# Recurrent loop of a graph network: separate semaphores for two scalings, and the order of paired waits at the high and low parts

**Profile.** One profiled execution on the slowest core, in us unless ns is written; L12 is line 12 of the kernel. 1 busy time (PEld: TensorE's weight loads), 2 busy tenths in 40 slices (PEclk: granted clock), 3 DMA queues, 4 the chain that ended last, 5 costly groups with the idle time before them and its releaser, 6 DMA issues. The chain is left out here.

```text
span 3578.1 us, 125215 instructions
## 1 busy us (share of the span) xinstructions
PE 2875.1 (80%) x44164; PEld 2050.7 (57%) x44164; DVE 2063.7 (58%) x11491; ACT 1153.5 (32%) x5313; POOL 994.7 (28%) x1406
## 2 busy tenths in 40 slices
PE   8799688888887888888676698459997978997985
PEld 6555577777777777777533333235554644554653
DVE  4477666666666666666554454315665554664562
ACT  0133344444444444444322233101114631112651
POOL 0265000000000000000074000008873527782530
PEclk9899555555555555555588655686778986776997
DMA  0233000000000000000053000003331223331210
GB/s 11 85 104 90 1 0 0 0 0 0 0 0 0 0 0 0 0 0 0 13 154 91 18 1 12 12 30 91 91 83 37 60 61 90 90 92 30 60 41 8
DMA packets 121110, 130.09 MB, mean 36 GB/s; under 512 B 74403, under 2 KB 93015, under 8 KB 120551
## 3 DMA queue, kind: packets, MB, share of 16 engines
q0 software_dynamic: 87040, 87.83, 9.1%
q1 hardware_dynamic: 31714, 37.24, 3.4%
q10 hardware_dynamic: 2306, 4.41, 0.3%
HBM read 124.83 MB, written 3.84 MB: 36 GB/s over the span
## 5 line engine op out<-in xcount | busy, mean ns | idle before, releaser
L813 POOL COPY l_h_all<-lstm_state 128x2 f32 x632 | 119.0, 188 | 1293.1 <-DVE lstm_state L801 1293.1
L678 PE MATMUL lstm_ps_a<-lstm_hi_b,lstm_w_rec 128*128 128x1 f16 x3792 | 202.6, 169 | 265.2 <-DVE lstm_hi_b L789 265.2
L678 PEld LDWEIGHTS lstm_ps_a<-lstm_hi_b,lstm_w_rec 128*128 128x128 f16 x3792 | 150.9, 107 | 317.0 <-DVE lstm_hi_b L789 317.0
L730 ACT ACTIVATE lstm_acted_b<-lstm_ps_b 128x3 f32<-128x3 f32 x632 | 109.5, 173 | 669.2 <-PE lstm_ps_b L686 669.2
L768 DVE SCALAR_TENSOR_TENSOR lstm_terms_b<-lstm_acted_b 128x2 f32<-128x2 f32 x632 | 102.0, 161 | 348.1 <-ACT lstm_acted_b L730 348.1
L1692 POOL DMA_INDIRECT mess_rows<-table,mess_index x170 | 216.1, 1271 | 240.3 <-DVE mess_index L1780 224.9
L1403 POOL DMA_INDIRECT scores_left<-table,scores_index x170 | 212.3, 1249 | 190.8 <-DVE scores_index L1491 149.0
L1405 POOL DMA_INDIRECT scores_right<-table_r,scores_index x170 | 209.1, 1230 | 51.8 <-issue 39.3
L1471 ACT ACTIVATE scores_fifth<-scores_z 125x256 f32<-125x256 f32 x170 | 65.4, 385 | 466.4 <-PE scores_z L1418 466.4
L1712 PE MATMUL mess_low<-mem_dst_hot,mess_parts 125*128 (+1 forms) x680 | 205.4, 384 | 0.0
L678 PE MATMUL lstm_ps_b<-lstm_hi_az,lstm_w_rec 128*128 128x1 f16 x3792 | 199.5, 168 | 0.0
(11 more groups left out here) (396 smaller groups left out, 9661.4 us busy)
## 6 DMA issues: line engine op xcount, KB each, us to landing
gin_attr<-edge_attr SPq DMA_DIRECT2D x85, 125.0 KB
sums_dst_row<-dst_row SPq DMA_DIRECT2D x17, 312.5 KB, 3.5
sums_prev_row<-prev_row SPq DMA_DIRECT2D x17, 312.5 KB, 4.4
scores_attr<-small_attr_t SPq DMA_DIRECT2D x170, 15.6 KB, 2.6
scores_left<-table,scores_index POOLq DMA_INDIRECT x170, 4.2
scores_right<-table_r,scores_index POOLq DMA_INDIRECT x170, 3.8
mess_rows<-table,mess_index POOLq DMA_INDIRECT x170, 4.1
sums_rows<-x_table,sums_index POOLq DMA_INDIRECT x85
```

The costliest lines, as they stand in the source:

```text
L678: ins = pe.matmul(out[:, at:at + 1], w_rec[:, k, part, m:m + P], hi_of[k], start=False, stop=False, skip_group_check=True)
L730: act.activation(acted_b[:, 0:3, 0], ps_b[:, par, 0:3 * BL].rearrange("p (g s) -> p g s", g=3)[:, :, s], ACT.Tanh, scale=0.5 / G_SCALE).th ...
L813: pool.tensor_copy(mem.h_all[:, :, bass.ds(t + u, 1)].rearrange("p k one -> p (k one)"), state[:, u, 0:3:2]).then_inc(h_kept, 1)
```

**Timings so far.**

| what | value |
|---|---|
| median of 3 executions | 3567.6 us (3567.31 to 3577.88) |
| profiled execution, its own time | 3579.85 us |
| span of its profile | 3578.1 us |
| mean granted TensorE clock | 0.677 |
| busy: TensorE matmul, VectorE, ScalarE, GpSimd | 80%, 58%, 32%, 28% |
| first and last high part of a (line 797) | 389.2 and 1756.7 us |

**Task.**

```python
def lstm_unbatched(x, Wih, Whh, bih, bhh):
    H = Whh.shape[1]
    xW = x @ Wih.T + (bih + bhh)
    def step(carry, xt):
        h, c = carry
        gates = xt + h @ Whh.T
        i, f, g, o = jnp.split(gates, 4)
        c = jax.nn.sigmoid(f) * c + jax.nn.sigmoid(i) * jnp.tanh(g)
        h = jax.nn.sigmoid(o) * jnp.tanh(c)
        return ((h, c), h)
    init = (jnp.zeros((H,), x.dtype), jnp.zeros((H,), x.dtype))
    _, hs = jax.lax.scan(step, init, xW)
    return hs

agg = jax.ops.segment_sum(x[src], dst, num_segments=N_NODES)
h = jax.nn.relu(agg @ W_gcn.T + b_gcn)
z = lstm_unbatched(h, Wih_e, Whh_e, bih_e, bhh_e)     # 10 wide
out = lstm_unbatched(z, Wih_d, Whh_d, bih_d, bhh_d)   # 256 wide
```

**Modification.** Line 642 makes one more semaphore, `oa_hi_scaled`. The scaling that feeds the high part of a counts on it, and the other scaling keeps `oa_scaled`, so that both are waited for at `n` (`t + u + 1`) in place of `2 * t + (2 * u + 1)` and `2 * t + (2 * u + 2)`. At three VectorE instructions that have two waits ahead of them (high part of b, high part of a, low part of a) the two waits change places. Instructions, operands and their order stay.

```diff
-        h_kept = ph.sem("h_kept")
+        h_kept, oa_hi_scaled = ph.sem("h_kept"), ph.sem("oa_hi_scaled")
...
+                    dve.wait_ge(b_tanh_c, n)
                     dve.wait_ge(ob_scaled, n)
-                    dve.wait_ge(b_tanh_c, n)
                     dve.tensor_tensor(hi_b[:, even:even + 1], o_b[:], tanh_b[:], ALU.mult).then_inc(b_hi, 1)
                     dve.wait_ge(oa_acted, n)
                     dve.scalar_tensor_tensor(out=o_hi[:], in0=acted_oa[:], scalar=1.0, in1=o_factor[:],
-                                             op0=ALU.add, op1=ALU.mult).then_inc(oa_scaled, 1)
+                                             op0=ALU.add, op1=ALU.mult).then_inc(oa_hi_scaled, 1)
                     dve.tensor_tensor(state[:, u, 2:3], o_b[:], tanh_b[:], ALU.mult).then_inc(b_state, 1)
                     dve.tensor_scalar(o_az[:], acted_oa[:], 1.0, H_SCALE / 2, ALU.add, ALU.mult).then_inc(oa_scaled, 1)
-                    dve.wait_ge(oa_scaled, 2 * t + (2 * u + 1))
                     dve.wait_ge(a_tanh_c, n)
+                    dve.wait_ge(oa_hi_scaled, n)
                     dve.tensor_tensor(hi_az[:, even, :], o_hi[:], tanh_az[:], ALU.mult).then_inc(a_hi, 1)
                     dve.wait_ge(b_state, n)
                     dve.tensor_tensor(lo_b[:, even:even + 1], state[:, u, 2:3], hi_b[:, even:even + 1], ALU.subtract).then_inc(b_lo, 1)
-                    dve.wait_ge(oa_scaled, 2 * t + (2 * u + 2))
+                    dve.wait_ge(oa_scaled, n)
                     dve.tensor_tensor(state[:, u, 0:2], o_az[:], tanh_az[:], ALU.mult).then_inc(a_state, 1)
+                    dve.wait_ge(a_state, n)
                     dve.wait_ge(a_hi, n + 1)
-                    dve.wait_ge(a_state, n)
                     dve.tensor_tensor(lo_az[:, (u + 1) % UL, :], state[:, u, 0:2], hi_az[:, even, :], ALU.subtract).then_inc(a_lo, 1)
```

**Forecast.** It took a chain of hand-overs with no engine full as the bound; 0.06 - 0.03 = 0.03 us a step, up to 0.10 where the tanh is last, 0.05 on average, times 632 is about 32 us: 3536 us, between 3500 and 3568.

**Outcome.** About level: a run takes 0.23% more time than it did.

The changed kernel takes 3576.91 us (median of 10 executions, 3574.08 to 3584.8) where the kernel before, run beside it, takes 3570.63 us (10 executions, 3563.33 to 3577.88): 1.0023 of the time before, with a 95% interval of 1.0013 to 1.0034. It is a little slower.

What follows compares the result with a forecast made beforehand.

Steps and rivals of the forecast that it cites:

- The loop is a chain in which the low part of a ends the step: Whole loop: hand-overs, 2.16 us a step, no engine full; a's low part ends the step, about 0.08 us before TensorE limits.
- The wait written first is quick, the one written second costs 0.06 us: VectorE instructions with two waits: one wait hands over in 0.04 us; the wait written second, ending last, adds 0.06 us.
- the detour: VectorE instructions with two waits: the extra 0.06 us read from the trace for the wait written second.
- So the low part starts 0.06 us earlier in every step: Low part of a: with the kept product's wait written first, it should be released 0.06 us earlier.
- At b's high part the detour passes to the scaling, a loss of 0.03 us: High part of b: the scaling ends after the tanh, so the start moves from 1002.20 to about 1002.23, losing 0.03 us.
- At a's high part, whose two waits also change places, little is won: High part of a: its two waits end nearly together, so swapping them wins little.
- The strongest way to the other side: b's high part pays 0.04 us every step, 25 us; a's earlier low part finds TensorE busy: 3593 us; slower given 0.09.

**Why the prediction was wrong.**

The forecast was 3536 us, faster by about 32, from a rule read off the trace: of two waits written ahead of a VectorE instruction, the one written second hands over 0.06 us later than the one written first. The change made the kernel slower by 0.23% (0.13% to 0.34%), 3576.91 against 3570.63 us.

The loop runs 632 steps, eight in a body, and two instructions of a step matter. The low part of half a (line 804) waits for a's high part and for the product kept in fp32 just ahead of it (line 801, the kept product). The high part of half b (line 789) waits for the scaling of b's output gate (line 784) and for the tanh of b's cell (line 737). A gap is the time from the end of what an instruction waits for to its start.

**Main cause.** The low part of a, from which the gain was to come, starts no earlier on average, and the high part of b starts later. At a's low part, swapping the waits put a register instruction, which makes the value `n + 1` for the second wait, between the first wait and its instruction, in six of eight steps; the wait for the kept product then holds up this register instruction, and the low part starts 0.12 or 0.13 us after the kept product, against 0.10 before and 0.04 where nothing stands between. At b's high part the scaling became the wait written second, and in seven steps of eight the high part starts 0.04 us later. With the counter of the kept product started one higher, so that both waits ask for `n + 1` and the register instruction comes ahead of both, the kernel took 3534.6 us, 0.9909 of the time before (0.9879 to 0.9938): its loop is 42 us shorter than that of the changed kernel through this alone. With only b's pair of waits put back in the old order the changed kernel took 3557.87 us, 0.9962 (0.9946 to 0.9978), and its loop is 22 us shorter.

Point by point:

- *The loop is a chain in which the low part of a ends the step, with some 0.08 us to be had before TensorE sets the pace.* Right. In the two quick steps of eight TensorE's loads for the low part follow the loads before them after 0.09 us, its own pace, and these steps take 2.11 us, where the others without a special delay take 2.19 or 2.20.
- *The wait written first is quick, the one written second costs 0.06 us.* Right where the two waits stand together: b's high part starts 0.10 or 0.11 us after the scaling now that this is second, 0.06 or 0.07 when it was first; a's low part starts 0.04 after the kept product wherever that wait is first and unbroken. The trace shows the detour: the wait written second stands in a semaphore instruction of its own on VectorE's sequencer, 0.021 us long, at the line of that wait.
- *So the low part starts 0.06 us earlier in every step.* This is the step that failed. It took the source's two lines for two waits of one instruction. Between them stood the making of a value, and the order of lines moved it from ahead of the waits to behind the first. Averaged over eight steps the gap is (6 x 0.125 + 2 x 0.035) / 8 = 0.10 us, the same as before: the 38 us that 0.06 x 632 would be are not there at all.
- *At b's high part the detour passes to the scaling, a loss of 0.03 us.* Right, a little small: 0.04, in seven steps of eight; in the fifth step of the body, where the tanh ends 0.03 after the scaling, the high part comes 0.03 sooner than before.
- *At a's high part, whose two waits also change places, little is won.* Not tested by itself. With b's pair put back, the high part of a starts 0.09 us after its tanh in most steps, against 0.10 or 0.11 before.
- *The strongest way to the other side: b's high part pays 0.04 in every step, 25 us, and the low part wins nothing, 3593 us.* This was the right side for another reason. The payment came (22 us), and the low part won nothing on average, but not because TensorE was busy.
- *The separate semaphore* had no term in the sum. Alone, with the waits in the old order, it gave 3565.38 us, 0.9983 (0.9970 to 0.9996).

The sum of the loop after, from the timelines: the high part of b starts on average 0.031 us later after the first VectorE instruction of the step (0.735 in seven steps and 0.665 in one, against 0.695), which is 20 us. From there to the low part of a it is 0.024 us shorter (0.76 in six steps and 0.67 in two, against 0.755 in six, 0.70 in one and 0.86 in one), which is 15 us; half of that is a delay of the kernel before, in which the kept product came 0.10 us late once in the eight steps of the body, and which no longer shows. Together 5 us more, and the loop is 3.8 us longer.

The Trainium skill bears on the mechanism. Its page "Perfetto Trace Analysis", section "Per-engine timelines", draws a VectorE instruction as handed to a wait queue, where it waits while the sequencer is free to decode the next, and a sequencer-only instruction as waiting in the sequencer itself. The trace agrees: what follows a wait on the register instruction starts 0.12 or 0.13 us after the releaser, what waits for itself 0.04. The same page of the Trainium skill, section "Identifying Dependency Chains", says that an instruction that waits on several engines may have separate semaphore instructions put ahead of it with the further conditions. The trace agrees, and here also where both waits are for VectorE's own instructions: at a's low part the kernel before has such a semaphore instruction in all 632 steps, the changed one in 158, and in the other 474 the register instruction has taken the wait.

Left open: what makes one VectorE instruction in a body 0.10 us late in the kernel before. With the separate semaphore alone, which takes two register instructions out of each step, it moved from the kept product of the seventh step to the high part of a in the eighth; in the changed kernel, and with only the pair at a's low part swapped, the delay does not show at either place.

**What to carry to other kernels.**

In a loop of short hand-overs, write the wait that ends last in the place whose hand-over the trace shows to be quick, here the first of the two, and let all waits of one instruction ask for one value, so that no register instruction falls between them: here 0.04 against 0.10 to 0.13 us, 632 times. Before swapping two waits, look in the compiled list, or among the sequencer's instructions at these lines in the profile, at what stands between them: the profile of the kernel before showed 474 register instructions at the line of the wait for a's high part. And see in each step of the unrolled body which of the two ends last, as the swap charges the slower hand-over to the other.

**What was not expected of the hardware.**

- Of two waits ahead of a VectorE instruction, the one written second is a semaphore instruction of its own, 0.021 us long, and hands over in 0.10 or 0.11 us; one that the instruction holds itself hands over in 0.04.
- A wait that falls to a register instruction ahead of a VectorE instruction, 0.040 us long, hands over in 0.12 or 0.13 us, three times one that the instruction holds itself.
- The delay of 0.10 us of one VectorE instruction, once in a body of eight steps, moved to another instruction when register instructions were taken out of the body. It was worth 0.11 us of a step of 2.26 where it showed.
